# A decoder layer on one core: the indirect scatter of routed rows issued ahead of the query preparation on GpSimd

## The chip, the core and the metric

The kernel runs on one core of a Trainium2 chip. The metric is the device time of one execution in microseconds (us). Before the change three executions took 2166.65, 2167.09 and 2170.08 us, median 2167.09.

## What is computed

One decoder layer over 32 sequences ("items" b = 0 to 31) of 256 rows and 256 columns, 16 heads of 16, all in fp32:

```python
x = layernorm(x + self_attention(x, wq, wk, wv))            # rotary embedding on q and k
x = layernorm(x + cross_attention(x, ctx, mask, Wq, bq, Wk, bk, Wv, bv, Wo, bo))
x = layernorm(x + mixture_of_experts(x, router_w, router_b, w1, b1, w2, b2))  # 8 experts, top 2, capacity limit
```

In the last line each row goes to its two best experts, at a place that follows from a running count of the rows before it, and rows beyond an expert's capacity are dropped.

## The kernel before

The program has two parts. The first (functions inside `attend`) does both attentions, the routing, and the scatter of each routed row into a table in device memory. The second (`run_experts`) runs the experts over this table and the last norm. The change lies in the first.

The first part goes in half steps. A half step works on the self attention or the cross attention of one item, and the order of these (the list `items`) is: self 0, self 1, self 2, then by turns cross b and self b+3, and at the end cross 29, 30 and 31. In half step h several pieces of this list are in work at once, each in another stage: `n = item(h+1)` is being projected and prepared, `s = item(h)` has its scores computed for the row maxima, `e = item(h-1)` has its shifted scores and exponentials, `p`, `q` and `r` (items h-2, h-3, h-4) are in the norms and in the routing. `emit` on every engine writes out one half step; every engine works off its own queue in order, and semaphores tie the queues together.

TensorE (PE) runs the half step as eight "duos" m = 0 to 7: the scores of two heads for `s` (line 661) and for `e` (lines 672 and 674), with other matmuls hung in between by slot. For the preparation of a cross item `n` the slots are: the key projection (L604) after duo 2, the query projection (L604) after duo 5, the transposes of the prepared keys (`make_stack("stack_k", *n, 0)`, L618) after duo 6, and the transposes of the prepared queries (`make_stack("stack_q", *n, 0)`, L618) after duo 7. Behind these stand the value projection of `s` (L580), and then duo 0 of the next half step. `make_stack` waits for the semaphore `pad`, which GpSimd raises.

Between projection and transposes VectorE (DVE) adds the bias out of PSUM (L1042, in its queue behind the row maximum L990 of duo 4 for the keys), and GpSimd (POOL) lays the result out per head in `padded`:

- `masked_keys(b)`: a copy of the mask (L1285) and two multiplications of keys by it (L1290).
- `query_parts(CROSS, b)`: waits for the query rows of VectorE, casts them to their high part (L1274) and subtracts it to get the low part (L1277). The second raises `pad` to the value that `make_stack("stack_q", ...)` waits for.
- `scatter(b)`: four indirect DMAs (L1383, one for each half of the rows and each of the two experts), each of 128 rows of 258 numbers. It is called for `settled = item(h-5)`, whose places and rows were written in earlier half steps. Nothing inside the first part reads what it stores; `gone`, the semaphore of these DMAs, frees the index tile and the buffer `send` for later items, and is waited for at the end of the part.

In the other half steps GpSimd does `turned_parts` (the same preparation for a self item, L1260 to L1277), `spread_positions`, `inverse_deviation`, `residual_with_bias` and `place`.

`settled` is a cross item and at most item 28 in 29 half steps; in 28 of them `n` is a cross item too (items 3 to 29, and 31), so that `query_parts` and `scatter` stand in the same half step.

Of the kernel before, what the change touches and what calls it, by code (L numbers as in the profile page):

```python
# [52 lines left out]
SELF, CROSS = 0, 1  # L53
# [84 lines left out]
def attend(nc, first_rows, first_weights, x_rows, x_cols, ctx_cols, mask_cols, w_self, w_cross, biases, tables, router, x2_out,  # L138
# [4 lines left out]
    with ctx:  # L143
# [167 lines left out]
        def item(k):  # L311

            return items[k] if 0 <= k < len(items) else None
# [9 lines left out]
        def is_of(T, at_item):  # L323

            return at_item is not None and at_item[0] == T
# [919 lines left out]
        def _(pool):  # L1245
            def ready():

                pool.sem_inc(fences["pool"])

            def turned_parts(b):  # L1250

                if tr_mm[SELF].due(b - 1):
                    pool.wait_ge(tr_mm[SELF].sem, tr_mm[SELF].count(b - 1))
                done = pad[SELF]
                for t in range(T2):
                    pool.wait_ge(qk_ev[SELF].sem, qk_ev[SELF].count(b, 3 * (t + 1)))
                    ready()
                    twice = [a[:, t, D:2 * D].rearrange("p (h r) -> p h r", r=R).unsqueeze(2)
                             .to_broadcast([P, H, PARTS, R]) for a in (qk, rot)]
                    nc.gpsimd.tensor_tensor(padded[SELF][:, t, K, :, :].rearrange("p h (c r) -> p h c r", r=R),  # L1260
                                            twice[0], twice[1], ALU.add).then_inc(done.sem, 1)
                nc.gpsimd.tensor_tensor(qk[:, :, 0:D], qk[:, :, 0:D], rot[:, :, 0:D], ALU.add).then_inc(done.sem, 1)
                query_parts(SELF, b)

            def query_parts(Y, b):

                if Y == CROSS:
                    pool.wait_ge(qk_ev[CROSS].sem, qk_ev[CROSS].count(b))
                else:
                    pool.wait_ge(pad[SELF].sem, pad[SELF].count(b, 3))  # L1270
                ready()
                whole = queries[Y].rearrange("p t (h r) -> p t h r", r=R)
                high, low = (padded[Y][:, :, Q, :, part * R:(part + 1) * R] for part in (HIGH, LOW))
                nc.gpsimd.tensor_copy(high.bitcast(F32R), whole).then_inc(pad[Y].sem, 1)  # L1274
                pool.wait_ge(pad[Y].sem, pad[Y].count(b, 4))
                ready()
                nc.gpsimd.tensor_tensor(low, whole, high, ALU.subtract).then_inc(pad[Y].sem, 1)  # L1277

            def masked_keys(b):

                s = pad[CROSS]
                if tr_mm[CROSS].due(b - 1):
                    pool.wait_ge(tr_mm[CROSS].sem, tr_mm[CROSS].count(b - 1))
                ready()
                nc.gpsimd.tensor_copy(mask_now[:, :], mask_all[:, b, :]).then_inc(s.sem, 1)  # L1285
                pool.wait_ge(s.sem, s.count(b, 1))
                pool.wait_ge(qk_ev[CROSS].sem, qk_ev[CROSS].count(b, 1))
                ready()
                for t in range(T2):
                    nc.gpsimd.tensor_scalar(padded[CROSS][:, t, K, :, :].rearrange("p h (c r) -> p h c r", r=R),  # L1290
                                            by_head(keys, t).unsqueeze(2).to_broadcast([P, H, PARTS, R]),
                                            mask_now[:, t:t + 1], None, ALU.mult).then_inc(s.sem, 1)

            def residual_sum(b):

                pool.wait_ge(res_in.sem, res_in.count(b))
                pool.wait_ge(ln[SELF].sem, ln[SELF].count(b, 4))
                ready()
                for t in range(T2):
                    nc.gpsimd.tensor_tensor(y[:, t, :], att[:, t, :], x_res[:, t, :], ALU.add).then_inc(ln[SELF].sem, 1)  # L1300

            def inverse_deviation(X, b):
                pool.wait_ge(ln[X].sem, ln[X].count(b, 10 if X == SELF else 9))
                ready()
                nc.gpsimd.tensor_scalar(veps[X][:, :], mv[X][:, :, 1], EPS, None, ALU.add).then_inc(ln_r[X].sem, 1)
                pool.wait_ge(ln_r[X].sem, ln_r[X].count(b, 1))
                ready()
                nc.gpsimd.tensor_tensor(rstd[X][:, :], veps[X][:, :], minus_half[:, :], ALU.pow).then_inc(ln_r[X].sem, 1)

            def residual_with_bias(b):  # L1310

                pool.wait_ge(ln[SELF].sem, ln[SELF].count(b))
                if ln[CROSS].due(b - 1, 5):
                    pool.wait_ge(ln[CROSS].sem, ln[CROSS].count(b - 1, 5))
                ready()
                nc.gpsimd.tensor_tensor(x1b[:, :, :], x1[b % 2][:, :, :], bias_o[:, :].unsqueeze(1).to_broadcast([P, T2, D]),
                                        ALU.add).then_inc(x1b_made.sem, 1)
# [20 lines left out]
            def spread_positions(b):  # L1338

                s = slotted  # L1340
                pool.wait_ge(count_ev.sem, count_ev.count(b, 1))
                if owned.due(b - 1):
                    pool.wait_ge(owned.sem, owned.count(b - 1))
                ready()
                for c in range(TOP):
                    op = nc.gpsimd.tensor_tensor(at_pos[:, c, :, :], pick[:, c, :, :], pos[:, :, :], ALU.mult)
                op.then_inc(s.sem, 1)
                if gone.due(b - 2):
                    pool.wait_ge(gone.sem, gone.count(b - 2))
                pool.wait_ge(chose.sem, chose.count(b))  # L1350
                ready()
                nc.gpsimd.tensor_copy(send[:, b % 2, :, :, D + 1], gate[:, :, :]).then_inc(s.sem, 1)
                nc.gpsimd.tensor_copy(send[:, b % 2, :, :, D], token[:, :].unsqueeze(1).to_broadcast([P, TOP, T2]))\
                  .then_inc(s.sem, 1)
# [20 lines left out]
            def scatter(b):  # L1375

                pool.wait_ge(slotted.sem, slotted.count(b))
                pool.wait_ge(rows_sent.sem, rows_sent.count(b))
                pool.wait_ge(slots_zero, EMPTY_PARTS * 16)
                ready()  # L1380
                for t in range(T2):
                    for c in range(TOP):
                        nc.gpsimd.indirect_dma_start(  # L1383
                            out=DRAMS.slots[:, :],
                            out_offset=bass.IndirectOffsetOnAxis(ap=slot_u[:, c, t:t + 1], axis=0),
                            in_=send[:, b % 2, c, t, :], in_offset=None, bounds_check=ROWS - 1, oob_is_err=False,
                        ).then_inc(gone.sem, 16)

            def emit(h, s, e, p, n, q, r):
                if is_of(SELF, p):  # L1390
                    residual_sum(p[1])
                    inverse_deviation(SELF, p[1])
                if n == (CROSS, 0):
                    pool.wait_ge(load_w.sem, load_w.count(0))
                    pool.wait_ge(masks.sem, masks.count(0))
                if is_of(CROSS, n):
                    masked_keys(n[1])
                if is_of(CROSS, n):
                    query_parts(*n)
                settled = item(h - 5)  # L1400
                if is_of(CROSS, settled) and settled[1] < NB - 3:
                    scatter(settled[1])
                if is_of(SELF, n):
                    turned_parts(n[1])
                if is_of(CROSS, r):
                    spread_positions(r[1])
                if is_of(CROSS, r) and p == (CROSS, NB - 1):
                    place(r[1])
                if is_of(CROSS, p):
                    inverse_deviation(CROSS, p[1])  # L1410
                if s == (CROSS, 0):
                    residual_with_bias(0)
                if is_of(CROSS, p) and p[1] + 1 < NB:
                    residual_with_bias(p[1] + 1)
                if is_of(CROSS, r):
                    if p != (CROSS, NB - 1):
                        place(r[1])
                    if r[1] >= NB - 3:
                        scatter(r[1])
# [12 lines left out]
            tables_for_routing()  # L1432
            pool.wait_ge(filled.sem, filled.count(0))
            half_steps(emit, pool)
            pool.wait_ge(gone.sem, gone.count(NB - 1))

# [590 lines left out]
```

## Time and profile before

| | |
|---|---|
| median of three executions | 2167.09 us |
| the profiled execution's own time | 2167.09 us |
| its span, first to last instruction | 2164.9 us |
| granted TensorE clock over the span | 0.98 |
| busy, share of the span | PE 95%, DVE 63%, ACT 46%, POOL 39% |

The span is the time between the first and the last instruction in the trace. The ends of matmuls are modelled, so a busy PE is not a PE at its peak. Idle time of an engine matters only where another engine waits for it.

### The profile page before, as it was taken

The page shows a single profiled execution, that of the slowest core. Times are in us where ns is not written, and L with a number is a line of the kernel's source. Part 1 is how long each engine was busy: PE and PEld are TensorE (multiplying, and loading weights), DVE is VectorE, ACT ScalarE, POOL GpSimd, SP SyncE. Part 2 cuts the span into 40 slices and gives each one's busy share as a digit, 9 for nine tenths or more (in the row PEclk, how much of TensorE's full clock was granted, in tenths as well). Part 3 has the DMA queues.
Part 4 walks back from the last instruction along what each step waited for, and adds up shares of the span by engine and source line. Part 5 has one row for each costly group of instructions (what it writes and reads, how often), then busy time and mean ns, then how long its engine had stood idle before and what let it go on. Part 6 is the DMA issues. An engine that isn't in the chain of part 4 may idle for free. (4 is left out here: it accounts for less than half of the span.)

```text
span 2164.9 us, 55184 instructions
## 1 busy us (share of the span) xinstructions
PE 2049.2 (95%) x21889; PEld 1514.6 (70%) x21891; DVE 1368.6 (63%) x2900; ACT 989.8 (46%) x1515; POOL 837.2 (39%) x1102
## 2 busy tenths in 40 slices
PE   7899999999999999999999999988799999999996
PEld 4667676677776667776766776766467787878785
DVE  5678888888888888788888788876211111111146
ACT  1455555555555555555555555545222222221233
POOL 3333453444444444444444544442411212222144
PEclk7899999999999999999999999999799999999998
DMA  3231112111010011010011010000033313332363
GB/s 96 97 116 49 41 41 79 35 57 41 29 39 29 30 33 38 26 30 26 25 30 37 25 33 24 25 26 17 22 81 81 74 31 87 83 73 30 86 220 151
DMA packets 99532, 118.81 MB, mean 55 GB/s; under 512 B 12144, under 2 KB 92221, under 8 KB 97232
## 3 DMA queue, kind: packets, MB, share of 16 engines
q1 hardware_dynamic: 69856, 83.75, 12.2%
q0 software_dynamic: 17184, 19.66, 5.1%
q10 hardware_dynamic: 12240, 11.88, 1.6%
q8 instruction: 177, 2.90, 0.6%
q14 instruction: 75, 0.61, 0.1%
HBM read 66.11 MB, written 56.12 MB: 56 GB/s over the span
## 5 line engine op out<-in xcount | busy, mean ns | idle before, releaser
L990 DVE TENSOR_REDUCE smax<-ps_s 128x4 f32<-128x1024 f32 x508 | 618.8, 1218 | 201.5 <-PE ps_s L661 196.8
L869 ACT ACTIVATE prob<-ps_e 128x1024 f32<-128x1024 f32 x508 | 519.7, 1023 | 489.5 <-PE ps_e L674 345.5
L1826 ACT ACTIVATE hid<-m_ps_h,b_sb 128x320 f32<-128x320 f32 x256 | 134.6, 527 | 392.3 <-PE m_ps_h L1780 392.3
L661 PE MATMUL ps_s<-stack_kh,stack_q 32*128 32x256 f32 x2032 | 304.2, 306 | 0.8 <-ACT stack_q L858 0.8
L674 PE MATMUL ps_e<-stack_q,stack_kh 32*128 32x256 f32 x2032 | 294.4, 280 | 0.0
L1780 PE MATMUL m_ps_h<-m_cols,w_sb 128*128 128x320 f32 x1024 | 290.7, 433 | 0.6 <-DVE m_cols L1849 0.6
L674 PE MATMUL ps_e<-stack_q,stack_kl 32*128 32x256 f32 x2032 | 291.0, 277 | 0.0
L1797 PE MATMUL m_ps_o<-w_sb,hid 128*128 128x256 f32 x1280 | 279.1, 379 | 1.3 <-DVE m_res L1878 1.3
L661 PE MATMUL ps_s<-stack_kl,stack_q 32*128 32x256 f32 x2032 | 275.8, 277 | 0.0
L1797 PEld LDWEIGHTS m_ps_o<-w_sb,hid 128*128 128x128 f32 x1280 | 243.1, 190 | 36.4 <-DVE m_res L1878 1.7
L1669 POOL DMA_INDIRECT sums_dram<-m_res,m_token x70 | 108.2, 1546 | 398.6 <-DVE m_res L1913 371.3
L701 PE MATMUL ps_w<-prob,val 128*32 128x256 f32 x4096 | 252.6, 388 | 1.2 <-ACT prob L869 1.2
L1780 PEld LDWEIGHTS m_ps_h<-m_cols,w_sb 128*128 128x128 f32 x1024 | 188.6, 190 | 68.2 <-issue 0.8
L672 PE MATMUL ps_e<-aux_q,aux_cross 4*128 4x256 f32 x1008 | 170.9, 328 | 37.3 <-issue 13.5
L1260 POOL TENSOR_TENSOR padded<-m_rows 128x512 f32<-128x512 f32 x64 | 81.6, 1276 | 315.9 <-issue 227.1
L674 PEld LDWEIGHTS ps_e<-stack_q,stack_kl 32*128 32x128 f32 x2032 | 201.0, 188 | 0.0
L674 PEld LDWEIGHTS ps_e<-stack_q,stack_kh 32*128 32x128 f32 x2032 | 199.9, 187 | 0.0
L672 PE MATMUL ps_e<-aux_q,aux_self 4*128 4x256 f32 x1024 | 172.9, 333 | 22.9 <-DVE smax L990 16.2
L661 PEld LDWEIGHTS ps_s<-stack_kl,stack_q 32*128 32x128 f32 x2032 | 194.3, 187 | 0.0
L661 PEld LDWEIGHTS ps_s<-stack_kh,stack_q 32*128 32x128 f32 x2032 | 192.5, 186 | 2.2 <-issue 2.1
L672 PEld LDWEIGHTS ps_e<-aux_q,aux_self 4*128 4x128 f32 x1024 | 96.9, 185 | 129.0 <-DVE smax L990 58.3
L701 PEld LDWEIGHTS ps_w<-prob,val 128*32 128x32 f32 x4096 | 121.4, 111 | 87.4 <-issue 5.2
(170 smaller groups left out, 3733.3 us busy)
## 6 DMA issues: line engine op xcount, KB each, us to landing
w_sb<-in_w SPq DMA_DIRECT2D x16, 1024.0 KB, 8.0
slot_rows_dram<-w_sb ACTq DMA_DIRECT2D x40, 258.0 KB, 2.5
m_rows<-slot_rows_dram SPq DMA_DIRECT2D x15, 645.0 KB, 5.5
xT<-in_xT SPq DMA_DIRECT2D x32, 256.0 KB, 3.0
ctxT<-in_ctxT SPq DMA_DIRECT2D x32, 256.0 KB, 2.7
x_res<-in_x SPq DMA_DIRECT2D x32, 256.0 KB, 2.9
sums_dram<-x SPq DMA_DIRECT2D x32, 256.0 KB, 2.1
c_rows<-sums_dram SPq DMA_DIRECT2D x8, 1024.0 KB, 15.5
```

Source lines behind the costliest of these rows:

```text
L661: return nc.tensor.matmul(out, stack_q[at_side][rows, g, t * P:(t + 1) * P], (stack_kh, stack_kl)[part][at_side][rows, g, :], start=(X == ...
L672: return nc.tensor.matmul(out, keys_of[:, t * P:(t + 1) * P], aux_q[at_side][rows, g, :], start=True, stop=False)
L674: return nc.tensor.matmul(out, (stack_kh, stack_kl)[part][at_side][rows, g, t * P:(t + 1) * P], stack_q[at_side][rows, g, :], start=False, ...
L701: mm = nc.tensor.matmul(work("pv", Y, half)[32 * j:32 * j + 32, gg * S:(gg + 1) * S], val[side((Y, b))][:, t, h, :], prob[:, h, t * S:(t + ...
L869: nc.scalar.activation(prob[:, h:h + 2, :].rearrange("p h s -> p (h s)"), shifted[:, :, :, :].rearrange("p h t s -> p (h t s)"), ACT.Exp, ...
L990: nc.vector.tensor_reduce(max_columns(X, p), scores[:, :, :, :], AX.X, ALU.max)\
L1260: nc.gpsimd.tensor_tensor(padded[SELF][:, t, K, :, :].rearrange("p h (c r) -> p h c r", r=R), twice[0], twice[1], ALU.add).then_inc(done.s ...
L1669: nc.gpsimd.indirect_dma_start(out=DRAMS.sums[:, :], out_offset=bass.IndirectOffsetOnAxis(ap=token_of[:, u, c:c + 1], axis=0), in_=res[:, ...
L1780: mm = nc.tensor.matmul(ps_h[:, n % 4, 0:HALF], w1_sb[pe_][:, k, m * P:(m + 1) * P], cols[:, u, k, half * HALF:(half + 1) * HALF], start=( ...
L1797: mm = nc.tensor.matmul(ps_o[:, c % 2, 0:D], hid[:, k, c * P:(c + 1) * P], w2_sb[:, pe_, k, :], start=(k == 0), stop=(k == FT - 1))
L1826: nc.scalar.activation(hid[:, m, half * HALF:(half + 1) * HALF], ps_h[:, (2 * m + half) % 4, 0:HALF], ACT.Gelu, bias=b1_sb[:, pe_, m:m + 1 ...
```

## The change

The call of `scatter` is moved ahead of the call of `query_parts` in GpSimd's order. Nothing is added or removed, and no wait inside the functions is changed.

```diff
                 if is_of(CROSS, n):
                     masked_keys(n[1])
-                if is_of(CROSS, n):
-                    query_parts(*n)
                 settled = item(h - 5)
                 if is_of(CROSS, settled) and settled[1] < NB - 3:
                     scatter(settled[1])
+                if is_of(CROSS, n):
+                    query_parts(*n)
                 if is_of(SELF, n):
                     turned_parts(n[1])
```

## Rows read from the trace of the kernel before

**Rows 1.** The page: busy time by engine, and the span in 40 slices.
```profile
PE 2049.2 (95%) x21889; PEld 1514.6 (70%) x21891; DVE 1368.6 (63%) x2900; ACT 989.8 (46%) x1515; POOL 837.2 (39%) x1102
...
PE   7899999999999999999999999988799999999996
...
PEclk7899999999999999999999999999799999999998
```

**Rows 2.** Busy time in one pair of half steps: PE, PEld, DVE, ACT, POOL, clock, DMA.
```profile
1012.54:1058.65 46.11, 44.62 (x607) 32.34 (x606) 38.28 (x77) 25.98 (x38) 21.28 (x31) 1.00 0.10 30
```

**Rows 3.** GpSimd's timeline in one half step: start, duration, line, idle before.
```profile
1005.75 3.12 POOL L1290 TENSOR_SCALAR padded<-m_rows,mask_now 128x512 f32<-128x512 f32 x2 [2.75 <-DVE m_rows L1042]
1010.02 0.61 POOL L1274 CAST padded<-queries 128x512 fp32r<-128x512 f32 x1 [1.15 <-DVE queries L1042]
1010.82 1.28 POOL L1277 TENSOR_TENSOR padded<-queries,padded 128x512 f32<-128x512 f32 x1 [0.19 <-POOL padded L1274]
1012.26 1.11 POOL L1383 DMA_INDIRECT slot_rows_dram<-send,slot_u  x1 [0.17 <-issue]
...
1016.23 0.97 POOL L1383 DMA_INDIRECT slot_rows_dram<-send,slot_u  x1 [0.30 <-issue]
1024.94 1.27 POOL L1260 TENSOR_TENSOR padded<-m_rows 128x512 f32<-128x512 f32 x1 [7.74 <-issue]
```

**Rows 4.** TensorE's timeline in the same half step.
```profile
1012.54 0.66 PE L618 MATMUL ps_w<-ident,padded 128*128 128x128 f32 x4
1013.03 1.89 PE L580 MATMUL ps_w<-wv,xT 128*128 128x256 f32 x8
1014.85 0.39 PE L672 MATMUL ps_e<-aux_q,aux_self 4*128 4x256 f32 x2
```

**Rows 5.** VectorE's timeline in the same half step.
```profile
1003.72 1.22 DVE L990 TENSOR_REDUCE smax<-ps_s 128x4 f32<-128x1024 f32 x1
1004.87 0.68 DVE L1042 TENSOR_TENSOR m_rows<-ps_w,bias_qk 128x512 f32<-128x512 f32 x1
...
1009.16 0.69 DVE L1042 TENSOR_TENSOR queries<-ps_w,bias_qk 128x512 f32<-128x512 f32 x1 [0.84 <-PE ps_w L604]
```

**Rows 6.** The timeline near the start, where TensorE did wait for GpSimd.
```profile
15.11 1.26 POOL L1277 TENSOR_TENSOR padded<-m_rows,padded 128x512 f32<-128x512 f32 x1 [0.18 <-POOL padded L1274]
...
16.43 0.29 PEld L618 LDWEIGHTS ps_w<-ident,padded 128*128 128x128 f32 x2 [2.76 <-POOL padded L1277]
```

**Rows 7.** The line of the indirect DMAs: duration ns min/median/max, first and last start.
```profile
L1383 POOL DMA_INDIRECT slot_rows_dram<-send,slot_u x128: 967/977/1238, 227.6 to 1568.0; - x128
```

**Rows 8.** GpSimd's timeline where an operation follows the scatter of a late item.
```profile
1551.58 0.97 POOL L1383 DMA_INDIRECT slot_rows_dram<-send,slot_u  x1 [0.30 <-DMA slot_rows_dram<-send,slot_u]
1552.56 0.41 POOL L1346 TENSOR_TENSOR at_pos<-pick,pos 128x16 f32<-128x16 f32 x2
```

**Rows 9.** The timeline in the half step that prepares cross item 31.
```profile
1483.24 0.61 POOL L1274 CAST padded<-queries 128x512 fp32r<-128x512 f32 x1 [0.92 <-DVE queries L1042]
1484.04 1.29 POOL L1277 TENSOR_TENSOR padded<-queries,padded 128x512 f32<-128x512 f32 x1 [0.19 <-POOL padded L1274]
...
1486.80 0.66 PE L618 MATMUL ps_w<-ident,padded 128*128 128x128 f32 x4
...
1489.31 0.39 PE L672 MATMUL ps_e<-aux_q,aux_cross 4*128 4x256 f32 x2 [1.85 <-DVE stack_kl L1008]
```

**Rows 10.** TensorE's timeline after three of its idle stretches.
```profile
1436.78 0.67 PE L580 MATMUL ps_w<-wv,ctxT 128*128 128x256 f32 x2 [1.68 <-DVE att L1094]
...
1459.94 0.39 PE L672 MATMUL ps_e<-aux_q,aux_cross 4*128 4x256 f32 x2 [3.24 <-DVE stack_kl L1008]
...
1573.08 1.47 PE L1749 MATMUL m_ps_h<-spin 128*128 128x512 bf16 x3 [4.37 <-PEq L143]
```

**Rows 11.** Busy times and granted clock (third from the end) after these stretches.
```profile
1435.11:1440.00 4.89, 3.22 (x36) 2.72 (x36) 2.15 (x6) 0.86 (x4) 0.00 (x0) 1.00 0.05 11
1460.44:1463.86 3.42, 3.42 (x48) 1.82 (x44) 1.87 (x3) 1.02 (x1) 0.76 (x4) 0.50 0.02 5
1464.00:1466.00 2.00, 2.00 (x39) 1.55 (x32) 0.55 (x1) 1.19 (x2) 0.00 (x0) 1.00 0.00 0
1573.08:1576.50 3.42, 3.24 (x11) 1.74 (x10) 1.07 (x3) 0.00 (x0) 0.00 (x0) 0.50 0.84 246
```

## The prediction

> **What bounds the kernel now.** I read the page first, then the busy times over one repetition of the pattern, then the timelines of GpSimd, TensorE and VectorE around the moved calls. The page says that PE is busy in 95% of the span, in tenths of 9 through the whole first part, at full clock [rows 1]. Over one pair of half steps, a self and a cross item, the 46.11 us hold 44.62 us of busy PE [rows 2]; 1.49 us are left. So PE's queue is the path that sets the end of the first part, and any time for which it stands still is paid unless it comes out of those 1.49 us. GpSimd is busy for 21.28 us of the 46.11 and looks as if it had room, but what counts is when it delivers: the transposes of the queries after duo 7 have a wait for it, and they are the last thing that PE can reach without it.
>
> **How much slack that place has.** The reader should put four rows beside each other. The last key operation of `masked_keys` ends at 1005.75 + 3.12 = 1008.87. GpSimd is then idle for 1.15 us, until VectorE has the queries (1009.16 + 0.69 = 1009.85), casts from 1010.02 and subtracts from 1010.82 to 1012.10 [rows 3, 5]. PE begins the transposes at 1012.54 [rows 4], 0.44 us after. Where PE truly stood waiting for this subtraction, it began 16.43 - (15.11 + 1.26) = 0.06 us after its end [rows 6]. So the query preparation may come 0.44 - 0.06 = 0.38 us later before PE feels it. I walked the same rows for all the half steps that hold both calls: in the 27 that prepare items 3 to 29 the idle stretch ahead of the cast is 1.14 to 1.16 us (0.85 once) and the transposes start 0.43 to 0.51 us after the subtraction. One calculation does for 27.
>
> **The moved calls.** The scatter is four issues. In its old place it runs from 1012.26 to 1016.23 + 0.97 = 1017.20, so 4.94 us, starts 0.17 us after the operation ahead of it, and hides in an idle stretch: the next GpSimd operation waits 7.74 us, until 1024.94 [rows 3]. All 128 issues of the program are alike, 0.97 to 1.24 us each [rows 7], with 0.30 between. What it waits for (places, rows to send) was done in earlier half steps, so it starts at once in the new place too. An operation behind the fourth issue starts 0.01 us after it [rows 8], so GpSimd holds its queue for the whole of the four issues, and no longer.
>
> New order: keys end at 1008.87, scatter from 1009.04 to 1013.98, cast from about 1013.99 (its input has been there since 1009.85), subtraction to 1013.99 + (1012.10 - 1010.02) = 1016.07. Before it was 1012.10, so it is 3.97 us later; less the 0.38 us of slack, PE stands still for 3.59 us. The idle 1.15 us that GpSimd had ahead of the cast is already used in this. From below nothing: if the issues took no longer than 1.15 + 0.38 us in all, PE would not notice. From above: if both joints take 0.30 us (the gap between issues) in place of 0.17 and 0.01, the stall is 4.01 us. I take 3.59, since the rows are those of the same instructions on the same engine.
>
> What is queued on PE behind the waiting transposes: the value projection of `s` and duo 0 of the next half step [rows 4], and with them everything else on that queue. What is late next: ScalarE's copy of the query stack, VectorE's values, the load of the next source that SyncE starts after the value projection, and after that the whole next half step, all 3.59 us later and in the same order to each other. GpSimd itself ends at 1016.07, before the 1017.20 of before, so nothing of its later work is late on its own account. The freed idle stretch ahead of 1024.94 gives nothing back, as no one waited for GpSimd there. Does the stall come back elsewhere? The key chain of the next pair starts from VectorE's maximum of a duo of that very half step [rows 5], so it moves with PE and the slack is as small in each repetition.
>
> 27 x 3.59 = 96.9 us. The 28th half step prepares item 31: idle ahead of the cast 0.92 us, subtraction ends at 1485.33, transposes at 1486.80 [rows 9]. Later by 0.17 + 4.94 + 0.01 - 0.92 = 4.20, slack 1.47 - 0.06 = 1.41, stall 2.79; behind it PE waits 1.85 us for VectorE anyway [rows 9], so between 0.9 and 2.8 us is paid. I take 2.
>
> **The clock after each stall.** This is the unknown part. PE's clock is at its full level (2.4 GHz, shown as 1.00) all through the repetition [rows 2]. The trace has two idle stretches of over 3 us that began at full clock, 3.24 and 4.37 us long [rows 10]. The clock went to 0.50 (1.2 GHz) 0.5 us after the end of the first and at the end of the second, and stayed there for 3.42 us each time; 1.68 us of idleness were followed by no fall [rows 10, 11]. A stall of 3.59 us lies between these two, so I expect a fall at most of the 28. Price of one: 3.42 us at half clock, filled with matmuls, is at most 1.71 us lost; it is 0 if the clock stays. I take 1.4, as a fall may come before the stall is over, when a part of the 3.42 us is idle anyway, and as PE's work is not all column streaming. 28 x 1.4 = 39.2 us.
>
> The Trainium skill ("TensorE: Matmul & The Clock Gate", the section on HAM oscillation) has the same thing as a rule: waits that recur in every tile put the clock back each time, and each tile's matmuls start at half rate. By the rule taken in full the last term would be 28 x 1.71 = 48 us, by the granted clock within the repetition as it stands, 0; the two long stretches here agree with it.
>
> Sum: 96.9 + 2 + 39.2 = 138 us. The profiled execution took 2167.09 us (span 2164.9), which is also the median, so 2167 + 138 = 2305 us.
>
> **The rivals.** A, the stall as above and the clock falling at most stalls: 2305, with its own range 2293 (price 1.0) to 2328 (stall 4.01, price 1.71, 28 times, is 160).
> B, the stall without the clock: the stretches of rows 10 stood among thinner work than these half steps, and the 3.59 us may be too short among dense matmuls. 96.9 + 2 = 99, so 2266. For it: after the start the page shows full clock in every slice up to the end of the first part [rows 1]. Against: that part holds no stretch as long.
> C, PE catches up: while it stands still VectorE and ScalarE empty their queues, and the 1.49 us of small gaps per pair vanish: 28 x 1.49 = 42 less, 2263, or 2224 without the clock's part. Against: these gaps stand far from the stall, mostly behind the maximum of the duo just computed, which no head start shortens.
> D, no slowing, the other side: GpSimd could take the cast up while the descriptors of the scatter are still being made, or make these faster in the new place. The change is free from the point where the four issues hold the queue for under 1.53 us (0.38 each, against 0.97 plus the gap of 0.30). Then 2167. Rows 8 speak against it. This is also the case in which the change does not do what the order in the code says.
> E, worse than A: a fall that lasts longer, or issues slowed by VectorE's work beside them: 2340.
>
> **How the numbers follow.** Chances: A 0.66, B 0.22, C 0.06, D 0.02, E 0.04. The likeliest is A, 2305. The range takes in B and the top of A: 2262 to 2326. About 0.2% (4.3 us) is what a measurement of this kernel can tell from no change; all cases but D lie far above it: slower 0.97, same 0.02, faster 0.01.
>
> **What would show it.** Right: in GpSimd's timeline the four issues directly behind the keys, then the cast with no wait for VectorE; at the query transposes an idle PE of about 3.6 us released by GpSimd's subtraction, 27 times; pairs of 50 us (B) or 51 us (A) in place of 46.1; granted clock over the first part well below 1.00 for A. Wrong: a cast that starts before the issues are through, small gaps gone from the rest of the pair (C), or transposes that start on time.

## The result and the profile after

The changed kernel takes 2309.02 us (median of four executions, 2306.36 to 2310.83); the kernel before takes 2166.87 us beside it. The ratio is 1.0654, with a 95% interval of 1.0635 to 1.0672: 142 us slower. The profiled execution has a span of 2306.1 us at a mean granted clock of 0.959, against 2164.9 us and 0.980 before.

The page of the changed kernel, busy times and the span in 40 slices:

```profile
PE 2091.8 (91%) x21891; PEld 1546.1 (67%) x21891; DVE 1383.5 (60%) x2900; ACT 993.1 (43%) x1515; POOL 838.7 (36%) x1102
...
PE   7899999899989999999899999997879999999996
...
PEclk8999999999999999999999999999879999999998
```

Against [rows 1], GpSimd's busy time is the same within 1.5 us and PE's share of the span has dropped by four points. The slices show next to nothing: in tenths, a stall of 3.5 us in 51 us is still a 9, and so is the clock. The busy times over one pair of half steps say more, the row that answers to [rows 2]:

```profile
1049.60:1100.66 51.06, 46.05 (x606) 33.43 (x606) 38.79 (x76) 26.11 (x38) 21.36 (x30) 0.97 0.09 27
```

The pair has grown from 46.11 to 51.06 us with the same instructions. PE is idle for 5.0 us of it in place of 1.5, and although nothing was added its busy time is 1.4 us longer, at a granted clock of 0.97 in place of 1.00. These are the two parts of the loss. GpSimd's timeline, which answers to [rows 3]:

```profile
1039.21 3.13 POOL L1290 TENSOR_SCALAR padded<-m_rows,mask_now 128x512 f32<-128x512 f32 x2 [2.74 <-DVE m_rows L1042]
1042.52 1.11 POOL L1383 DMA_INDIRECT slot_rows_dram<-send,slot_u  x1 [0.17 <-issue]
...
1046.49 0.97 POOL L1383 DMA_INDIRECT slot_rows_dram<-send,slot_u  x1 [0.30 <-issue]
1047.46 0.63 POOL L1274 CAST padded<-queries 128x512 fp32r<-128x512 f32 x1
1048.28 1.26 POOL L1277 TENSOR_TENSOR padded<-queries,padded 128x512 f32<-128x512 f32 x1 [0.19 <-POOL padded L1274]
```

The scatter starts 0.17 us after the keys and lasts 4.94 us; the cast follows with no gap and names no releaser, as its input had been there for 4 us. From the end of the keys to the end of the subtraction it is 7.20 us, before it was 3.23. TensorE's timeline, which answers to [rows 4]:

```profile
1045.76 0.31 PE L674 MATMUL ps_e<-stack_q,stack_kl 32*128 32x256 f32 x2
1049.60 1.11 PE L618 MATMUL ps_w<-ident,padded 128*128 128x128 f32 x4 [3.53 <-POOL padded L1277]
```

PE stands still for 3.53 us, and the releaser is GpSimd's subtraction. The four transposes then take 1.11 us where they took 0.66 [rows 4]: they run at half clock. The busy times of the half-clock stretch around the end of the stall, with the granted clock third from the end:

```profile
1048.98:1052.39 3.41, 2.79 (x9) 2.44 (x10) 0.00 (x0) 0.59 (x1) 0.56 (x1) 0.50 0.00 0
```

The clock fell at 1048.98, 0.6 us before the stall was over, and came back at 1052.39. Of the 3.41 us PE worked 2.79. The trace has such a stretch around the end of each of the 27 stalls that belong to items 3 to 29, all of 3.41 us. In all, 30 waits of PE for this subtraction cost 103.1 us; 28 of them stand behind the moved scatter, the other two at the start (2.73 and 2.13 us), where the kernel before has them too (2.36 and 1.19 us):

```profile
  PE ps_w L618: 103.1, 30
```

### The profile page after: what moved, and what is told of

Same layout as the page of the kernel before. It is cut to its first block and busy times, and to the rows that moved or that the text cites. A ratio compares the mean times of both kernels' runs of the same rounds, so it can differ in the third digit from the quotient of the medians.

```text
span 2306.1 us, 55186 instructions
## 1 busy us (share of the span) xinstructions
PE 2091.8 (91%) x21891; PEld 1546.1 (67%) x21891; DVE 1383.5 (60%) x2900; ACT 993.1 (43%) x1515; POOL 838.7 (36%) x1102
## 5 line engine op out<-in xcount | busy, mean ns | idle before, releaser
L618 PE MATMUL ps_w<-ident,padded 128*128 128x128 f32 x1024 | 178.3, 301 | 106.5 <-POOL padded L1277 103.1
L618 PEld LDWEIGHTS ps_w<-ident,padded 128*128 128x128 f32 x1024 | 120.2, 150 | 131.9 <-POOL padded L1277 109.2
```

The source lines that it names most:

```text
L618: mm = nc.tensor.transpose(work(name, Y, half)[:, gg * S + t * P:gg * S + (t + 1) * P], padded[Y][:, t, part, HG * g:HG * g + HG, :] .rear ...
```

## The experiments

A pair is timed from the start of the query transposes for item 3 to that for item 29 (key transposes in the kernels with the scatter ahead of the keys), divided by 26. Before: (1427.93 - 227.90) / 26 = 46.16 us. Changed: (1561.27 - 229.85) / 26 = 51.21 us, so 5.05 us more per pair: 3.53 us idle and 1.52 us besides. "The rest" below is always what a pair took over 46.16 us, less the idle stretch. PE's last matmul runs some 0.06 us into the stall, so the idle stretch is that much shorter than the lateness. The edits are shown shortened.

**1. The changed order with the stall filled.** TensorE runs constant matmuls while it waits.

```diff
+                take_bank(name, Y, b, half)
+                keep_warm(12, work(name, Y, half))      # query transposes of cross items only
                 pe.wait_ge(pad[Y].sem, pad[Y].count(b, ...))
-                take_bank(name, Y, b, half)
```

> The changed order, but while TensorE stands still ahead of the query transposes it runs 12 matmuls of constants (128x512 bf16, about 0.22 us each, some 2.6 us) into the bank that the transposes then overwrite. The stall itself stays at about 3.5 us per pair of half steps. Theory (stall plus a fall of the clock): no fall to 0.50 after these stalls any more, pairs of about 49.6 us in place of 51.2, time 2309 - 28 x 1.5 = about 2266. Rival (the part above the stall itself is queues of other engines that start anew, not the clock): the clock rows change but the pair stays near 51.2 and the time near 2309.

Measured: 2269.00 us, ratio 1.0465 (1.0445 to 1.0485). TensorE's timeline and the busy times of the pair before it:

```profile
1072.65 2.77 PE L559 MATMUL ps_w<-spin 128*128 128x512 bf16 x12
1076.23 0.66 PE L624 MATMUL ps_w<-ident,padded 128*128 128x128 f32 x4 [0.81 <-POOL padded L1283]
```

```profile
1026.55:1076.23 49.68, 47.43 (x618) 33.47 (x618) 38.77 (x76) 26.08 (x38) 21.31 (x30) 1.00 0.09 28
```

The transposes begin no earlier, 1076.23 - 1072.65 = 3.58 us after PE had nothing left to do for the kernel, but they take 0.66 us again and the clock stays at 1.00. Pairs are 49.75 us, 3.59 over 46.16, so the rest is gone. Twelve useless matmuls at each of the 28 stalls save 40 us. The rival, queues that start anew, is out: these start anew here too.

**2. The old order with copies ahead of the queries.** The scatter stays behind the queries, and no DMA stands ahead of them.

```diff
+                if is_of(CROSS, n) and is_of(CROSS, settled):
+                    for _ in range(6):
+                        copy_aside()          # tensor_copy of 128x512, after the one before
                 if is_of(CROSS, n):
                     query_parts(*n)
                 if is_of(CROSS, settled) and settled[1] < NB - 3:
                     scatter(settled[1])
```

> The old order, but GpSimd runs six copies of 128x512 numbers (about 0.61 us each and 0.18 us of wait between, some 4.7 us, no DMA) ahead of the query preparation; the scatter stays behind it. Added work that is not in the reference, the results of which nobody reads. Theory (only the time for which GpSimd's queue is held matters): the cast comes about as late as in the changed kernel, time 2300 to 2310. Rival (the indirect DMAs themselves, their descriptors or their traffic beside the other engines, cost it): 2167 to 2200.

Measured: 2308.75 us, ratio 1.0651 (1.0627 to 1.0675). GpSimd's and TensorE's timelines:

```profile
1097.63 0.61 POOL L1399 COPY idle_rows<-bias_qk 128x512 f32<-128x512 f32 x1 [0.17 <-POOL idle_rows L1399]
1098.19 0.61 POOL L1276 CAST padded<-queries 128x512 fp32r<-128x512 f32 x1
```

```profile
1100.31 0.90 PE L620 MATMUL ps_w<-ident,padded 128*128 128x128 f32 x3 [2.79 <-POOL padded L1279]
```

The busy times of the half-clock stretch:

```profile
1098.10:1104.92 6.82, 4.61 (x16) 3.42 (x16) 1.52 (x5) 1.13 (x2) 5.56 (x7) 0.50 0.05 15
```

The loss needs no indirect DMA, only a held queue: the cast starts 4.40 us after the keys in place of 1.15, and less the slack of 0.38 and the 0.07 us that the last matmul runs on this gives the stall. But the near equality of the two times says less than it seems to: the stall is 2.79 us here and not 3.53, and the pair (51.18 us) has a rest of 2.23 us. The half-clock stretch is 6.8 us in 25 of 27 pairs and begins 2.2 us before the stall is over, at 1098.1, where it was 0.6 us in the changed kernel. So a shorter stall with a longer fall gave the same time.

**3. A longer stall.** One more copy of 0.6 us between scatter and queries.

```diff
                     scatter(settled[1])
+                if is_of(CROSS, n) and is_of(CROSS, settled):
+                    nc.gpsimd.tensor_copy(idle_rows[:, :], bias_qk[:, :])
                 if is_of(CROSS, n):
                     query_parts(*n)
```

> The changed order with one more copy of 128x512 numbers (about 0.6 us, nobody reads it) between the scatter and the query preparation, so every stall grows from 3.5 to about 4.1 us. Theory 1 (stall and clock add up, as the prediction summed them): 27 x 0.6 = 16 us more, 2325. Theory 2 (the fall of the clock now comes earlier within the stall, so that as much more of the half-clock stretch is spent idle; the pair keeps its 51.2 us): 2307 to 2312.

Measured: 2344.48 us, ratio 1.0819 (1.0796 to 1.0842). Both theories missed, on the same side: 35 us more than the changed kernel, where 16 or 0 were expected. TensorE's timeline and the busy times of the stall, of the half clock behind it, and of the pair:

```profile
1121.08 1.11 PE L619 MATMUL ps_w<-ident,padded 128*128 128x128 f32 x4 [4.07 <-POOL padded L1278]
```

```profile
1117.03:1121.08 4.05, 0.00 (x1) 0.00 (x1) 2.56 (x4) 1.02 (x1) 3.50 (x5) 0.63 0.07 21
1121.08:1124.90 3.82, 3.82 (x11) 3.27 (x12) 0.00 (x0) 0.58 (x1) 0.00 (x0) 0.50 0.00 0
1121.08:1173.18 52.10, 46.57 (x606) 33.80 (x606) 38.78 (x76) 26.10 (x38) 21.85 (x31) 0.96 0.09 26
```

The stall grew by 0.53 us, as meant. The rest grew too, from 1.52 to 2.11 us (pairs of 52.33): in 20 of the 27 pairs the clock is down for 6.8 us in place of 3.4, and the 3.8 us of it behind this stall are all filled with work.

**4. The scatter ahead for every other item.**

```diff
+                ahead = is_of(CROSS, settled) and settled[1] % 2 == 0
-                if is_of(CROSS, settled) and settled[1] < NB - 3:
+                if ahead and settled[1] < NB - 3:
                     scatter(settled[1])
                 if is_of(CROSS, n):
                     query_parts(*n)
+                if is_of(CROSS, settled) and not ahead and settled[1] < NB - 3:
+                    scatter(settled[1])
```

> The scatter is ahead of the query preparation for the even items only (14 half steps), behind it for the odd ones. Theory (each stall pays for itself, clock included): half of the loss, 2167 + 71 = 2238. Rival (the clock falls only where the stalls recur in every pair): 14 x 3.55 = 50 more, 2217.

Measured: 2252.15 us, ratio 1.0388 (1.0368 to 1.0409): 85.5 us for 14 stalls, where half of the loss would be 71. Two pairs take (1508.82 - 231.68) / 13 = 98.24 us, 5.93 over twice 46.16, of which 3.51 are idle and 2.42 the rest. The clock does fall after stalls that come 98 us apart, for 6.8 us in 11 of 14. Each stall is paid for by itself, and here each costs more than in the changed kernel: 5.93 against 5.05 us, at the same idle stretch.

**5 to 7. One, two and three of the four issues ahead.** `scatter` takes a first and an end of its issues.

```diff
                 if is_of(CROSS, settled) and settled[1] < NB - 3:
-                    scatter(settled[1])
+                    scatter(settled[1], 0, k)          # k = 1, 2, 3
                 if is_of(CROSS, n):
                     query_parts(*n)
+                if is_of(CROSS, settled) and settled[1] < NB - 3:
+                    scatter(settled[1], k)
```

> One of the four issues ahead of the query preparation, three behind it. By the slack: 0.17 + 1.11 + 0.01 = 1.29 us of GpSimd against 1.15 us of idle and 0.38 us of slack, so nothing reaches TensorE: 2167, no change. Rival (any issue ahead costs, or the slack is smaller than read): 0.14 us per pair for each tenth that the slack lacks, up to 2171.

> Two of the four issues ahead. Late by 0.17 + 2.39 + 0.01 - 1.15 = 1.42 us, less 0.38 of slack: stalls of about 1.04 us, 28 times, 29 us: 2196, with the clock at its full level after them. Rival (the loss is per scatter and not per microsecond of lateness): half of 142, 2238, or all of it, 2309.

> Three of the four issues ahead. Stalls of about 1.04 + 1.28 = 2.32 us, 28 times, 65 us. Theory (a stretch of this length is too short for the clock to fall, as 1.68 us was): 2232. Rival (it falls here too, at 1.4 us each): 2271, granted clock after the stalls 0.50.

Measured, one ahead: 2168.05 us, ratio 0.9998 (0.9983 to 1.0013): free, as the slack says. Two ahead: 2212.45 us, ratio 1.0199 (1.0173 to 1.0225), 16 us above the 2196 of the theory. Three ahead: 2303.68 us, ratio 1.0623 (1.0597 to 1.0648), which the theory had at 2232. TensorE's timeline at a stall with three ahead, and the busy times of the half-clock stretch and of the pair:

```profile
1094.51 1.11 PE L618 MATMUL ps_w<-ident,padded 128*128 128x128 f32 x4 [2.24 <-POOL padded L1277]
```

```profile
1093.31:1100.13 6.82, 5.62 (x32) 4.43 (x36) 2.61 (x5) 0.66 (x2) 2.15 (x2) 0.50 0.03 11
1043.44:1094.51 51.07, 47.31 (x606) 34.26 (x606) 39.21 (x76) 26.12 (x38) 21.37 (x30) 0.93 0.09 26
```

The stall of 2.24 us is as computed (2.32 us of lateness, of which PE's last matmul covers 0.07), but the clock falls, for 6.82 us, of which PE works 5.62. The fourth issue costs 1.28 us of GpSimd per pair and almost nothing in time: 2303.68 against 2309.02. With two ahead the stall is 0.97 us and the clock falls after 11 of 27. Within this one execution, most pairs without a fall are 47.2 us long and most pairs with one 48.5 to 48.6, so 1.4 us for a fall of 3.4 us. A pair of each kind:

```profile
1182.71:1229.91 47.20, 44.71 (x605) 32.34 (x606) 38.34 (x77) 26.13 (x39) 21.40 (x30) 1.00 0.11 30
991.26:1039.88 48.62, 46.17 (x606) 33.49 (x606) 38.28 (x77) 26.09 (x39) 21.35 (x30) 0.97 0.10 27
```

**8. The scatter ahead of the keys.** Here `scatter` stands in front of `masked_keys`, where GpSimd waits 2.74 us for the keys.

```diff
+                settled = item(h - 5)
+                if is_of(CROSS, settled) and settled[1] < NB - 3:
+                    scatter(settled[1])
                 if is_of(CROSS, n):
                     masked_keys(n[1])
-                settled = item(h - 5)
-                if is_of(CROSS, settled) and settled[1] < NB - 3:
-                    scatter(settled[1])
                 if is_of(CROSS, n):
                     query_parts(*n)
```

> The scatter still further ahead, in front of the key preparation, where GpSimd waits 2.75 us for the keys. It would run from about 1003.0 to 1008.0 of the old trace, the keys end 2.6 us late at 1011.5, and the key transposes, which have 1.14 us of slack, wait 1.5 us; the query transposes then find their input ready. Theory (slack against the lateness at each wait): 28 x 1.5 = 42 us, 2209, no fall of the clock. Rival (a scatter ahead of the queries costs the same wherever it stands): 2309.

Measured: 2279.96 us, ratio 1.0511 (1.0486 to 1.0535), 71 us above the theory. TensorE's timeline, and the busy times of the half clock after the stall and of the pair:

```profile
1129.67 0.66 PE L618 MATMUL ps_w<-ident,padded 128*128 128x128 f32 x4 [1.48 <-POOL padded L1290]
```

```profile
1130.57:1136.90 6.33, 6.33 (x37) 5.51 (x37) 2.18 (x4) 1.95 (x3) 1.07 (x1) 0.50 0.00 0
1129.67:1180.64 50.97, 47.80 (x605) 34.82 (x606) 38.27 (x76) 26.16 (x38) 21.34 (x31) 0.93 0.10 26
```

The stall came out at 1.48 us, as computed; the query transposes no longer wait. The clock goes down after 26 of 27 of these stalls, and the rest is 2.53 us per pair. The one pair without a fall is 47.48 us long.

**9 and 10. Experiments 8 and 7 with the stall filled,** 5 matmuls of constants at the key transposes in the ninth and 8 at the query transposes in the tenth, by an edit like that of experiment 1.

```diff
+                if warm:                                # 5 or 8, in the 28 half steps with both calls
+                    take_bank(name, Y, b, half)
+                    keep_warm(warm, work(name, Y, half))
                 pe.wait_ge(pad[Y].sem, pad[Y].count(b, ...))
-                take_bank(name, Y, b, half)
+                if not warm:
+                    take_bank(name, Y, b, half)
```

> The scatter in front of the key preparation, as in the run before this one (2279.96 us, where stalls of 1.49 us at the key transposes were each followed by 3.4 or 6.8 us at half clock), with 5 matmuls of constants (128x512 bf16, some 1.1 us) run by TensorE while it waits there. Theory (the rest above 28 x 1.49 is the clock): no falls, pairs of 46.1 + 1.5 = 47.6 us, 2167 + 42 = 2209. Rival (the keys that come late hold up VectorE or ScalarE as well): 2280, at full clock.

> Three issues ahead of the query preparation, with 8 matmuls of constants (some 1.7 us) run by TensorE in each stall of 2.25 us. Theory: no falls, pairs of 48.4 us, 2167 + 28 x 2.3 = 2231. Rival (the loss of 2.8 us per pair above the stall, larger than in the changed kernel, is not the clock): 2304.

Measured: 2208.15 us, ratio 1.0195 (1.0179 to 1.0210), and 2233.30 us, ratio 1.0305 (1.0290 to 1.0321). The busy times of a pair of each, first the ninth, then the tenth:

```profile
1082.08:1129.84 47.76, 45.81 (x610) 32.75 (x611) 38.24 (x76) 26.09 (x38) 21.33 (x31) 1.00 0.10 28
```

```profile
1054.30:1102.72 48.42, 46.53 (x613) 33.04 (x613) 39.16 (x76) 26.11 (x38) 21.33 (x30) 1.00 0.09 28
```

Full clock, and both times within 2.3 us of the 2209 and 2231 that stall times 28 gave. So what their partners lost above the stall was the clock. By the lengths of the pairs it cost 50.17 - 47.54 = 2.63 us in experiment 8, 51.02 - 48.46 = 2.56 in 7, and 51.21 - 49.75 = 1.46 in the changed kernel.

**11. The old order with TensorE's first waits filled,** in search of a version that is faster than both. The filler stands ahead of the wait as in experiment 9.

```diff
+                warm = {("stack_k", SELF, 0, 0): 10, ("stack_q", SELF, 0, 0): 6,
+                        ("stack_q", SELF, 0, 1): 4}.get((name, Y, half, b), 0)
```

> The old order; TensorE runs 4 to 10 matmuls of constants where it waits for GpSimd's preparation of the first two self items, in the first 40 us, in which the trace of before shows half clock for about half of the time. Theory (a filled wait keeps the clock up here too, and the matmuls that follow run at full rate): up to 8 us less than the kernel before, 2159 to 2165. Rival (the start is bound by the other engines' chain, or the filler outlasts the wait): 2167 or up to 3 us more.

Measured: 2166.15 us, ratio 0.9996 (0.9987 to 1.0006): no difference. The clock still goes to half three times in the first 75 us, though for less of them (mean granted clock 0.82 against 0.75 before). Why this gives nothing back was not looked into. None of the versions beats the kernel before.

What the pairs took, in us. With filler, the fourth column is the time from the start of the filler to the transposes, in the mean:

| kernel | first to last | pair | idle at the wait | rest | falls of the clock |
|---|---|---|---|---|---|
| before | 227.90 to 1427.93 | 46.16 | 0 | 0 | none |
| changed | 229.85 to 1561.27 | 51.21 | 3.53 | 1.52 | 27 of 3.4 us |
| 1, filled | 230.40 to 1523.78 | 49.75 | 3.60 with filler | 0.0 | none |
| 2, copies | 230.33 to 1561.07 | 51.18 | 2.79 | 2.23 | 27, mostly 6.8 us |
| 3, longer | 231.18 to 1591.84 | 52.33 | 4.06 | 2.11 | 27, mostly 6.8 us |
| 6, two ahead | 227.45 to 1470.10 | 47.79 | 0.97 | 0.66 | 11 of 3.4 us |
| 7, three ahead | 228.68 to 1555.14 | 51.02 | 2.25 | 2.61 | 27, mostly 6.8 us |
| 8, before keys | 228.15 to 1532.58 | 50.17 | 1.48 | 2.53 | 26, mostly 6.8 us |
| 9, 8 filled | 226.50 to 1462.64 | 47.54 | 1.58 with filler | -0.2 | none |
| 10, 7 filled | 230.18 to 1490.17 | 48.46 | 2.30 with filler | 0.0 | none |

In experiment 9 some 0.2 us of each stall did not reach the length of the pair; where it was made up is not shown.

## Why the prediction was right, and where it was not

**The stall.** Forecast 3.59 us per pair: 4.94 us of scatter and two joints, less 1.15 us of idle GpSimd and 0.38 us of slack. The trace after has 3.53 us of idle PE, and the filled kernel, in which nothing but lateness is left, 3.59 us per pair. Experiment 5 agrees with the slack (one issue fits in it), experiments 6 and 7 with the sum at other lengths, experiment 8 with the same sum at another wait. That the held queue is enough, without a DMA ahead of the queries, experiment 2 shows.

**The clock.** Forecast 1.4 us each. The rest of a pair is 1.52 us, and filling the stall took 1.46 of it away, 40 us in all. The size was taken from rows of [rows 11], and the reason for taking less than 1.71, that a part of the half clock falls into the stall, is what the trace shows: 0.62 of the 3.41 us lie in the stall, and half of the 2.79 us of work is 1.40. That the size came out is also luck: in experiment 4 the same stall, 98 us from the next, was mostly followed by a fall of 6.8 us, and its rest was 2.42. The Trainium skill ("TensorE: Matmul & The Clock Gate", HAM oscillation) has it that waits which recur with each tile put the clock back each time; experiments 1, 9 and 10 agree, as they differ from their partners in the filled wait alone and gain 40, 72 and 70 us. The waits in its example are of some 3 to 5 us; here shorter ones, of 0.97 to 2.25 us in experiments 6 to 8, did it too.

**What failed in the reasoning** is the condition for a fall. The text took the length of the idle stretch as the measure, with 1.68 us as safe and 3.24 us as enough, and weighed rival B (stall without the fall) at 0.22 by it. Experiments 6 to 8 contradict this: the clock fell after 2.25 us in 27 of 27 pairs, after 1.48 in 26 and after 0.97 in 11, and most of the falls after 2.25 and 1.48 us were twice as long as those after 3.53. My expectations for 6, 7 and 8 missed by 16, 72 and 71 us for this reason. The stretch of 1.68 us in [rows 10] was followed by none, so length alone does not decide; what stands around the wait counts, and which part of it, no run here separates. The trace of the kernel before held a warning that the prediction did not use. At 1518.45 the clock fell, 0.4 us after an idle stretch of only 0.98 us. TensorE's timeline, and the busy times before and after the fall:

```profile
1518.08 0.39 PE L672 MATMUL ps_e<-aux_q,aux_cross 4*128 4x256 f32 x2 [0.98 <-DMA aux_q<-nrows]
```

```profile
1515.00:1518.45 3.45, 2.47 (x37) 1.94 (x37) 1.12 (x4) 2.62 (x5) 1.12 (x1) 1.00 0.25 84
1518.45:1521.86 3.41, 3.41 (x36) 1.89 (x36) 0.00 (x0) 1.25 (x2) 1.87 (x2) 0.50 0.05 18
```

The forecast did not suffer from it, as 3.53 us lies above both values. Also the price of a fall is no constant: the rest per pair went from 1.5 to 2.6 us in the experiments with a fall in nearly every pair.

**The last stretch** was under-priced. The query transposes of item 29 came 1561.27 - 1427.93 = 133.3 us later, where 27 x 3.59 + 26 x 1.4 = 133.3 were forecast. That they agree to the tenth is luck: the profiled execution of the changed kernel was already 1.8 us ahead at the key transposes before its first stall (223.63 against 225.44), so the 27 stalls cost 135.1 us. From item 29 to the start of the experts (TensorE at 1573.08 before [rows 10], now as below) another 141.1 - 133.3 = 7.8 us were lost, where 1.4 + 2 + 1.4 = 4.8 had been forecast:

```profile
1714.18 1.53 PE L1749 MATMUL m_ps_h<-spin 128*128 128x512 bf16 x4 [4.08 <-PEq L143]
```

The stall itself was 2.71 us (2.79 forecast). How the 7.8 us divide is not shown. They need not all be the stall, as the granted clock of this stretch is also lower, 0.83 against 0.88. Its busy times in the kernel before, then in the changed one:

```profile
1427.93:1573.08 145.15, 113.37 (x1296) 80.27 (x1297) 71.70 (x192) 55.79 (x83) 52.79 (x95) 0.88 0.07 21
```

```profile
1561.27:1714.18 152.91, 120.09 (x1294) 84.17 (x1295) 70.63 (x188) 55.02 (x82) 49.03 (x91) 0.83 0.06 19
```

The same stretch took 144.0 and 144.9 us in experiments 5 and 11, which add no stall, so about a microsecond of the 7.8 can be chance. In the profiled executions the loss is 141.2 us against 138 forecast, and these 3 us are the difference.

**The rivals.** B (stall without the fall) is out by the 27 stretches at half clock and by experiment 1. The sign that the prediction gave for A, a granted clock well below 1.00 over the first part, was too strong all the same: it is 0.97 there. C (PE catches up) is out: with the stall filled, a pair costs the full 3.59 us. D is out by GpSimd's timeline, in which nothing starts before the fourth issue is through. E did not come; experiment 3 shows that another half microsecond of stall is enough for falls of 6.8 us in 20 of 27 pairs and 2344 us.

## What to carry to other kernels

Before work is moved ahead on a queue with much idle time, subtract: the idle stretch ahead of the next operation that someone waits for, plus the slack of the waiting engine, against what is put in. Here that was 1.15 + 0.38 us against 4.94, on an engine that was busy for 39% of the time. A stall on TensorE then costs more than its length, since the matmuls behind it may run at half clock (here in 11 of 27 pairs after stalls of only 0.97 us); if it can't be removed, matmuls of constants into a bank that is about to be overwritten kept the clock up and gave back 40 to 72 us here. And two versions that take the same time need not have the same stall: look at the wait before you compare totals.

## What was unexpected

- Falls of the clock after stalls of 0.97 to 2.25 us. Most of those after 1.48 and 2.25 us lasted 6.8 us, twice as long as those after 3.53 us in the changed kernel.
- Pairs that settle at nearly the same 51.2 us with stalls of 3.53, 2.79 and 2.25 us. In the changed kernel the falls come 51.2 us apart from the first to the last. What holds the pair at this length was not tried.
- In the changed order a small subtraction of VectorE (L1001, two inputs in SBUF) lasts 0.62 us beside GpSimd's cast, where the same one took 0.18 us before. VectorE's timeline of the changed kernel, and of the kernel before:

```profile
1047.51 0.62 DVE L1001 TENSOR_TENSOR smax_parts<-smax,smax_parts 128x16 f32<-128x16 f32 x1
```

```profile
1013.96 0.18 DVE L1001 TENSOR_TENSOR smax_parts<-smax,smax_parts 128x16 f32<-128x16 f32 x1
```

It starts 0.05 us after the cast and ends 0.04 us after it (1047.46 + 0.63 = 1048.09). The Trainium skill ("SBUF — State Buffer", Who interferes with whom) says that a VectorE instruction with two SBUF inputs and a GpSimd instruction that reads SBUF exclude each other for the whole instruction; the row agrees. It cost nothing here, as PE stood still.
